# Memory layers and tropical layer in one stage: maxima from PSUM, distances on ScalarE, strip weights in one instruction; graph masks on VectorE; expert bias as one product per bank

### What does this kernel compute?

```python
# product-key memory (layer 8), x of b x n x 128, 8 heads, 2 x 128 keys
scores, idx = top_k(sim, 16)                       # of 128 keys, in each half
index = idx[0][..., :, None] + 128 * idx[1][..., None, :]
score = scores[0][..., :, None] + scores[1][..., None, :]
final_scores, pk_idx = top_k(score, 16)
final_indices = take_along_axis(index, pk_idx)     # rows of the tables
final_scores = softmax(final_scores)
k = einsum('bnhk,bnhkd->bnhd', final_scores, keys_table[ind])
v = einsum('bnhk,bnhkd->bnhd', final_scores, values_table[ind])
# ... causal attention over k and v, 8 heads, times Wo
# tropical layer (layer 4), 128 -> 512 features
t = max(x[:, None, :] + Wt[None, :, :], axis=-1) + bt
# ... convex and concave pieces of t, a gelu and a sigmoid branch, times Wd
# graph layers 3, 5, 7
att = where(adj > 0, e, NEG); att = softmax(att)
# experts (layers 1, 2, 6)
y = h @ W + b
```

### Which lines change?

- Tropical units: ScalarE's copy and the SBUF buffers `spread` are gone. VectorE reads the spread row in PSUM, in halves of 512 tokens, so a unit has four instructions of 512 columns where it had two of 1024. Three PSUM banks hold spread rows (before: two); the third was the bank `misc`, whose uses now share `q_bank` with the memory layer's.
- Rows of the final candidates: VectorE compared positions (800 columns), multiplied (800) and reduced (800). Now ScalarE writes the 16 x 50 differences of place and position in 16 instructions (`measure`), and one VectorE instruction compares with zero and multiplies, two rounds behind the rank of the candidates; the reduction stays.
- Strip weights: one instruction of 128 columns per quarter in place of four of 32.
- Rows of the next tile are copied out in round 27 in place of 28.
- Graph masks: VectorE's instruction in place of GpSimd's, between the normalisation and the copy of h.
- Experts' bias: one product of 512 columns opens the bank, in place of one of 128 columns at the end of each tile.

```diff
@@ graph layers
-                        pool.tensor_scalar(bias[k][:, :, :], adj_t[k][:, :, :], 0, mask_value, ALU.is_le,
-                                           ALU.mult).then_inc(s_bias, 1)
+                def make_bias(n, k):
+                    dve.wait_ge(s_adj[k], START + (n - k) * 8 + 16)
+                    dve.wait_ge(s_turn if over_rows else s_em, START + n * TILES)
+                    dve.tensor_scalar(bias[k][:, :, :], adj_t[k][:, :, :], 0, mask_value, ALU.is_le,
+                                      ALU.mult).then_inc(s_bias, 1)
...
                     if front:
                         norm(*front)
+                        make_bias(*front)
                         copy_h(*front)
@@ experts (layers 1, 2; the third product of layer 6 likewise)
+                    pe.matmul(down[j % 2][:, :], core.ones_row[:, :], b2[:, j % E, :, :].rearrange("o t d -> o (t d)"),
+                              start=True, stop=False)
                     for t in range(TILES):
                         o = down[j % 2][:, t * P:(t + 1) * P]
                         for f in range(F):
-                            pe.matmul(o, hidden[j % 2][f][:, t * P:(t + 1) * P], w2[:, j % E, f, :],
-                                      start=(f == 0), stop=False)
-                        last = pe.matmul(o, core.ones_row[:, :], b2[:, j % E, :], start=False, stop=True)
+                            last = pe.matmul(o, hidden[j % 2][f][:, t * P:(t + 1) * P], w2[:, j % E, f, :],
+                                             start=False, stop=(t == TILES - 1 and f == F - 1))
@@ memory and tropical
+    APART_AT = {at + 1: h for at, h in FINAL_AT.items()}
+    FIND_AT = {at + 2: h for at, h in FINAL_AT.items()}
-    WEIGH_AT, WEIGHED_AT, TURN_AT, ROWS_AT = 25, 26, 27, 28
+    WEIGH_AT, WEIGHED_AT, TURN_AT, ROWS_AT, FIRST_MIX_AT = 25, 26, 27, 27, 28
-    AHEAD = 2
+    AHEAD = 3
-        cast, misc = core.bank[5:7], core.bank[7]
+        cast, misc = core.bank[5:8], q_bank
@@ finals, VectorE
-                    dve.tensor_copy(pos_f[:, :], pos[:, :]).then_inc(s_final, 1)
-                    dve.tensor_tensor(same[:, :, :], places[:, :].unsqueeze(1).to_broadcast([P, K, CAND]),
-                                      pos_f[:, :].unsqueeze(2).to_broadcast([P, K, CAND]), ALU.is_equal).then_inc(s_final, 1)
-                    dve.tensor_tensor(same[:, :, :], same[:, :, :],
-                                      cand_row[:, h % HH, :].unsqueeze(1).to_broadcast([P, K, CAND]),
-                                      ALU.mult).then_inc(s_final, 1)
-                    dve.tensor_reduce(row_f[:, h, :], same[:, :, :], AX_X, ALU.add).then_inc(s_final, 1)
+                    dve.wait_ge(s_apart, START + T * H + h)
+                    dve.tensor_scalar(minus_pos[:, :], pos[:, :], -1.0, None, ALU.mult).then_inc(s_final, 1)
+
+                def find_rows(T, h):
+                    dve.wait_ge(s_apart, START + T * H + h + 1)
+                    dve.scalar_tensor_tensor(out=same[:, :, :], in0=apart[:, :, :], scalar=0.0,
+                                             in1=cand_row[:, h % HH, :].unsqueeze(1).to_broadcast([P, K, CAND]),
+                                             op0=ALU.is_equal, op1=ALU.mult).then_inc(s_found, 1)
+                    dve.tensor_reduce(row_f[:, h, :], same[:, :, :], AX_X, ALU.add).then_inc(s_found, 1)
@@ ScalarE
+                def measure(T, h):
+                    act.wait_ge(s_final, START + (n + 1) * FINAL)
+                    if n:
+                        act.wait_ge(s_found, START + (n - 1) * FOUND + 1)
+                    for r in range(K):
+                        last = act.activation(apart[:, r, :], places[:, :], ACT.Identity, bias=minus_pos[:, r:r + 1],
+                                              scale=1.0)
+                    last.then_inc(s_apart, 1)
...
-                def copies(n):
-                    act.wait_ge(s_max, START + n * TOGETHER + TOGETHER)
-                    for g in range(2):
-                        act.wait_ge(s_cast, START + n * 2 + g + 1)
-                        act.activation(spread[n % AHEAD][:, g * NODES:(g + 1) * NODES], cast[g][:, :],
-                                       ACT.Copy).then_inc(s_spread, 1)
@@ strip weights
-                    for b in range(TURNS):
-                        dve.tensor_tensor(mix[Q % 2][:, b:QROUNDS:TURNS, :, b * H:(b + 1) * H],
-                                          now[:, b, :, :].unsqueeze(3).to_broadcast(shape),
-                                          head_mask[:, :].unsqueeze(1).unsqueeze(1).to_broadcast(shape), ALU.mult
-                                          ).then_inc(s_mix, 1)
+                    dve.tensor_tensor(steps_of[Q % 2], now.unsqueeze(3).to_broadcast(shape),
+                                      head_mask[:, :].unsqueeze(1).unsqueeze(1).to_broadcast(shape), ALU.mult
+                                      ).then_inc(s_mix, 1)
@@ maxima
-                    for cc in range(TOGETHER):
-                            dve.scalar_tensor_tensor(out=acc[w % 2][:, cc, :], in0=spread[n % AHEAD][:, :],
-                                                     scalar=wt[:, c, d:d + 1], in1=acc[w % 2][:, cc, :],
-                                                     op0=ALU.add, op1=ALU.max).then_inc(s_max, 1)
+                    for g in range(2):
+                        dve.wait_ge(s_cast, START + n * 2 + g + 1)
+                        row = cast[(n * 2 + g) % AHEAD][:, :]
+                        for cc in range(TOGETHER):
+                            best_so_far = acc[w % 2][:, cc, g * NODES:(g + 1) * NODES]
+                                dve.wait_ge(s_max, START + ((n - 1) * 2 + g) * TOGETHER + cc + 1)
+                                dve.scalar_tensor_tensor(out=best_so_far, in0=row, scalar=wt[:, c, d:d + 1],
+                                                         in1=best_so_far, op0=ALU.add, op1=ALU.max).then_inc(s_max, 1)
@@ TensorE, casts
-                        pe.wait_ge(s_spread, START + n * 2 + g + 1)
-                        pe.matmul(cast[g][:, :], row, stacked[:, d // ROWS, g * NODES:(g + 1) * NODES],
+                        i = n * 2 + g
+                        if i >= AHEAD:
+                            pe.wait_ge(s_max, START + (i - AHEAD + 1) * TOGETHER)
+                        pe.matmul(cast[i % AHEAD][:, :], row, stacked[:, d // ROWS, g * NODES:(g + 1) * NODES],
                                   start=True, stop=True).then_inc(s_cast, 1)
```

More of the change, by code:

```diff
@@ L263, in _ @@
                                      adj[bass.ds(n, 1)].rearrange("a (t p) m -> p (a t) m", p=P)).then_inc(s_adj[k], 16)
[L265 to L275, removed]
-                        pool.tensor_scalar(bias[k][:, :, :], adj_t[k][:, :, :], 0, mask_value, ALU.is_le,
-                                           ALU.mult).then_inc(s_bias, 1)
             @block.vector
             def _(dve):
-                for s, c in ((s_em, TILES), (s_turn, TILES)):
+                for s, c in ((s_em, TILES), (s_turn, TILES), (s_bias, 1)):
                     dve.sem_inc(s, c)
@@ L722, in _ @@
             def _(sp):
-                for dst, src in ((w1, w1_in), (b1, b1_in), (w2, w2_in), (b2, b2_in)):
+                for dst, src in ((w1, w1_in), (b1, b1_in), (w2, w2_in),
+                                 (b2, b2_in.unsqueeze(2).to_broadcast([1, E, TILES, D]))):
                     sp.dma_start(dst[:], src).then_inc(s_w, 16)
@@ L929, in _ @@
                             pe.nop(nofuse=True)
+                            pe.matmul(third[c % 2][:, :], core.ones_row[:, :],
+                                      b3[:, c, :, :].rearrange("o t d -> o (t d)"), start=True, stop=False)
                             for t in range(TILES):
                                 o = third[c % 2][:, t * P:(t + 1) * P]
-                                pe.matmul(o, h2[c % 2][:, t * P:(t + 1) * P], w[:, 2, c, :], start=True, stop=False)
-                                last = pe.matmul(o, core.ones_row[:, :], b3[:, c, :], start=False, stop=True)
+                                last = pe.matmul(o, h2[c % 2][:, t * P:(t + 1) * P], w[:, 2, c, :],
+                                                 start=False, stop=(t == TILES - 1))
                             last.then_inc(s_3, 1)
@@ L2021, in batch_of, with use, chunk_uses, meuses @@
         return n if k % TURNS == offset and 0 <= n < NT * BATCHES else None
-    for slot, k in mem_rounds():
+    uses = {}
+    def use(*name):
+        uses[name] = len(uses)
+    def chunk_uses(w, s):
+        j, p = (w - 1) * CHUNKS + s // PIECES, s % PIECES
+        if p == 0:
+            if j:
+                use("out", j - 1)
+            use("classic", j)
+        if p == PIECES - 1:
+            use("gate", j)
+    def meuses(slot, k):
         if batch_of(slot, k, FLIP_AT) is not None:
-            q_use("flip", batch_of(slot, k, FLIP_AT))
+            use("flip", batch_of(slot, k, FLIP_AT))
@@ L2034, in memory_and_tropical @@
```

(61 more changed lines are left out.)

113 lines of the change are left out of this document (55 added, 58 removed).

### What did one profiled run look like?

The page is one execution under the profiler, slowest core; times in us unless marked ns, Lnnn a source line. Parts: engine busy times, 40 slices in busy tenths (PEclk is TensorE's granted clock), DMA queues, the critical chain, the costliest instruction groups (busy, mean ns, idle before and its releaser), DMA issues. The chain is left out here.

```text
span 25288.9 us, 337474 instructions
## 1 busy us (share of the span) xinstructions
PE 16573.3 (66%) x91305; PEld 11695.9 (46%) x91432; DVE 18250.6 (72%) x38638; ACT 11256.9 (45%) x19940; POOL 13400.0 (53%) x12518
## 2 busy tenths in 40 slices
PE   8979999999999834454555554555545555544444
PEld 5749999999999521132222231222232222332222
DVE  5548888888888359947888748888748888644442
ACT  2328888888888324532333322333422333411111
POOL 2216666666666110004777706777607777427776
PEclk9979999999999965565666665666665666655555
DMA  0012222222222000002333302333203333213333
GB/s 24 13 27 48 48 48 48 47 48 48 48 48 48 13 21 2 0 16 63 94 94 94 90 21 76 94 94 94 76 19 94 94 93 93 62 40 103 103 104 96
DMA packets 673495, 1507.89 MB, mean 60 GB/s; under 512 B 224402, under 2 KB 301207, under 8 KB 671388
## 3 DMA queue, kind: packets, MB, share of 16 engines
q0 software_dynamic: 524288, 1116.47, 18.3%
q1 hardware_dynamic: 148252, 380.32, 4.5%
HBM read 1482.72 MB, written 6.95 MB: 59 GB/s over the span
## 5 line engine op out<-in xcount | busy, mean ns | idle before, releaser
L2234 POOL DMA_INDIRECT fm_ring<-in_table,fm_rowsT x8192 | 8682.4, 1060 | 3094.5 <-issue 2476.8
L2435 DVE SCALAR_TENSOR_TENSOR fm_acc<-fm_spread,fm_wt,fm_acc 128x1024 f32<-128x1024 f32 x4064 | 5000.3, 1281 | 1221.5 <-ACT fm_spread L2603 1138.8
L1567 POOL DMA_INDIRECT f_from_src<-source_table,f_src_row x4096 | 4054.2, 990 | 2451.1 <-DVE f_src_row L1611 1226.4
L1820 PE MATMUL bank<-f_spread,f_is_low 128*128 128x320 f32 x32768 | 4937.4, 310 | 1.9
L1820 PEld LDWEIGHTS bank<-f_spread,f_is_low 128*128 128x128 f32 x32768 | 4811.8, 188 | 7.9 <-issue 7.7
L2772 PE MATMUL bank<-fm_ring,fm_mix 128*32 128x256 f32 x16384 | 1981.4, 571 | 3654.7 <-DMA fm_ring<-in_table,fm_rowsT 3599.9
L1756 ACT ACTIVATE f_is_low<-f_apart,f_one 128x512 fp32r<-128x512 f16 x4096 | 2966.7, 724 | 981.9 <-PE bank L1820 452.6
L2603 ACT ACTIVATE fm_spread<-bank 128x512 f32<-128x512 f32 x4096 | 2218.0, 595 | 2348.7 <-PE bank L2819 1454.2
L1701 DVE TENSOR_TENSOR f_spread<-f_parts,bank 128x1280 fp32r<-128x1280 f32 x2048 | 2923.0, 1476 | 13.7 <-PE bank L1820 13.7
L1750 ACT ACTIVATE f_apart<-f_numbers,f_minus_low 128x512 f16<-128x512 f16 x4096 | 2894.4, 707 | 13.8 <-DVE f_minus_low L1667 13.8
L2819 PE MATMUL bank<-fm_stacked,fm_choose 96*128 96x512 bf16 x4096 | 1965.2, 561 | 1181.3 <-ACT fm_spread L2603 1166.5
(11 more groups left out here) (390 smaller groups left out, 26478.0 us busy)
## 6 DMA issues: line engine op xcount, KB each, us to landing
f_low_row<-dst_bits SPq DMA_DIRECT2D x256, 512.0 KB
f_high_row<-dst_bits SPq DMA_DIRECT2D x256, 512.0 KB
fm_ring<-in_table,fm_rowsT POOLq DMA_INDIRECT x8192
g_adj<-in_adj SPq DMA_DIRECT2D x64, 1024.0 KB, 5.4
f_from_src<-source_table,f_src_row POOLq DMA_INDIRECT x4096
fm_stacked<-fm_parts SPq DMA_DIRECT2D x96, 64.0 KB, 2.0
f_w<-in_experts_w SPq DMA_DIRECT2D x4, 1152.0 KB
out<-x_resident SPq DMA_DIRECT2D x1, 4096.0 KB, 15.9
```

What stands on the lines that cost most here:

```text
L1567: pool.indirect_dma_start(out=from_src[k][:, c, :], out_offset=None, in_=scratch[0][:, :], in_offset=bass.IndirectOffsetOnAxis(ap=src_row[ ...
L1820: last = pe.matmul(region(b), is_low[r][:, b * P:(b + 1) * P], spread[c // TOGETHER % 2][:, q, c % TOGETHER, :, :].rearrange("p h f -> p ( ...
L2234: pool.indirect_dma_start(out=ring[k % RING][:, j, :], out_offset=None, in_=io["table"][:, :], in_offset=bass.IndirectOffsetOnAxis(ap=rows ...
L2435: dve.scalar_tensor_tensor(out=acc[w % 2][:, cc, :], in0=spread[n % AHEAD][:, :], scalar=wt[:, c, d:d + 1], in1=acc[w % 2][:, cc, :], op0= ...
```

### How fast was the old version?

| what | us or share |
|---|---|
| median of the runs | 25287.17 (25268.79 to 25292.87) |
| the profiled execution's own time | 25290.66 |
| its span | 25288.9 |
| busy: PE, DVE, ACT, POOL | 16573.3 (66%), 18250.6 (72%), 11256.9 (45%), 13400.0 (53%) |
| gathers of the memory layer, L2234, x8192 | 8682.4 busy, 1060 ns each |
| maxima, L2435, x4064 | 5000.3 busy, 1281 ns each |
| copies of spread rows, L2603, x4096 | 2218.0 busy, 595 ns each |
| graph masks, L276, x48 | 343.0 busy, 7146 ns each |

### What did the forecast say?

It took GpSimd to bound the mixed stages and VectorE the tropical stage alone. Terms of -420, +175, +30, -40, -20 and -10 summed to -285, giving 25005 us, range 24650 to 25370.

### What happened to the run time?

New time over old: 0.9599, so faster.

The kernel after takes 24266.58 us, median of 4 runs (24259.77 to 24275.45), against 25281.65 for the kernel before in the same series: a ratio of 0.9599 with a 95% interval of 0.9582 to 0.9615. The forecast was 25005 us in a range of 24650 to 25370. The direction was right; the gain is over three times the one forecast, and lies outside the range.

A forecast was written before the change was run, and what follows sets the result against it.

The forecast's parts named there:

- GpSimd is the limit of a mixed stage: Mixed stages: GpSimd sets the pace, waiting 20.3 us for TensorE in 3000 us, while VectorE waits 364.8 for spread rows.
- instructions with two SBUF inputs lengthen the gathers: Mixed stages: VectorE's two-SBUF-operand instructions, above all maxima, make gathers 1.09 us against 0.97; PSUM reads should leave GpSimd alone.
- The gain of a mixed stage: Gathers freed by maxima from PSUM: 130 to 150 us gained in each of three mixed stages, -420 us.
- the discount: Mixed stages: 250 us offered, 130 to 150 counted; bunched ranking, ScalarE's distances and the shared bank add waits.
- The strip weights: VectorE in a mixed stage: strip weights give back about 60 us, helping keep its work level.
- The cost of the halves: VectorE's maxima at 512 columns: a unit +0.42 us with overlap, +215 us for the 512 units of a stage.
- 40 us of waits: Tropical stage alone: some 40 us of VectorE's waits come off the +215, leaving +175.
- The slots without gathers at both ends of a mixed stage: Gatherless slots at both ends of the mixed stages: add 30 us.
- The masks: Graph masks without GpSimd's 7.1 us latency: about -40 us.
- The bias products: Experts' bias products in layers 1, 2 and 6: -20 us.
- The memory stage at the end: Last stage, which has no tropical work and gathers of 0.97 us: -10 us.
- The way to a slower time: VectorE becomes the mixed stages' limit: no gain there, +175 and +30 stay, about 25400 us; chance of slower 0.20.

### Why was the prediction right in direction and wrong in size?

The main cause of the gain of 1015 us is that GpSimd's gathers, which set the pace of the mixed stages, are no longer held up by VectorE's maxima. With the maxima from PSUM as the only edit, a gather fell from 1.09 to 0.99 us and each mixed stage from 3180 to 3051 us; with the same instructions of 512 columns on the SBUF copies it stayed at 1.08 us and 3190 us. That is some 385 us of the 618 that the three mixed stages lost. It has a price, 127 us in the tropical stage that runs alone, so the whole kernel took 25012.99 us with this edit, 311 less than the kernel before beside it. The other two causes gave 506 us together: contention from the other side, GpSimd's masks slowing VectorE (183 us), and the alternation of one-row and full products on TensorE (323 us). The time was 738 us under the forecast; the bias products account for 303 of that, the mixed stages for 228, the masks for 143 and the tropical stage alone for 58.

Step by step:

- **That GpSimd is the limit of a mixed stage, although VectorE is busier, was right.** It waited 20 us for TensorE in 2871 us of gathers before, and 58 in 2670 after.
- **That instructions with two SBUF inputs lengthen the gathers, and the one from PSUM does not, was right.** It was read from single gathers in the order of time and is now shown by a pair of kernels that differ only in where the row is read and in the ScalarE copy that this needs. The Trainium skill, in SBUF — State Buffer, section Who interferes with whom, states that a VectorE instruction with two SBUF inputs contends with a GpSimd instruction that reads SBUF. The traces agree: a gather that met only maxima took 1.246 us before and 0.945 after.
- **The gain of a mixed stage, 130 to 150 us, was mis-sized: it is 206.** The step that failed is the discount. 250 us were on offer, and almost half was struck off for fear that VectorE would become the limit. It did not: the gathers gave back 234 us, of which GpSimd lost only 38 to longer waits, and the stretch that they fill fell from 2871 to 2670 us. Maxima from PSUM gave 129 us a stage. Finding the candidates' rows with VectorE again costs 53 us a stage, and taking the third bank away costs 9; the passes had been booked only as room for VectorE, and the bank with no time of its own, though with the passes back the gathers took 0.986 us against 0.976, and GpSimd waited 85 us for TensorE to free the ring and not 58. Some 16 us are left for the strip weights, the earlier copy of rows and the joined bank; they were not tried one by one. The strip weights gave VectorE less room than the 60 us forecast, which was all that they had cost: they fell from 62 us for 496 instructions to 36 for 128. The three terms come from different base kernels and need not add up exactly.
- **The cost of the halves was put too high: +0.42 us a unit (one feature's row for two chunks, four maxima of 512 columns in place of two of 1024), less 40 us of waits, +175 us for the tropical stage alone. It is 0.23 us a unit, and +117.** The duration of one instruction was right (751 ns forecast, 743 measured). But VectorE starts one instruction before the last has ended: four take 2.73 us from start to end, not 4 x 0.74 = 2.97. The sum took the durations and allowed too little for that overlap. The 40 us of waits were missed the other way: VectorE's waits for spread rows in this stage fell only from 49 to 33 us.
- **The slots without gathers at both ends of a mixed stage were to add 30 us in all, and added nothing**: all but the gather stretch took 305 us a stage before and 304 after.
- **The masks were booked at -40 us and brought -183.** Only GpSimd's own 7.1 us of latency was seen. With the masks back on GpSimd the graph layers took what they had before, to within some 2 us a group. GpSimd's mask made VectorE's product of four elements last 3.93 us in place of 0.16 and the scaling of h behind it 2.92 us in place of 0.87, in 13 of the 16 graphs of layer 3. That is some 76 of the 86 us that this layer lost; both instructions lie ahead of the product with h. In layer 5 the mask met others: in its first group, which lost 12 us, the 16 instructions of the normalisation, the 16 that add the mask and the four that turn the sign of the row maxima took 9.6 us less in all (0.34 us each and not 0.63, 0.69 and not 0.87, 0.17 and not 1.32). Not all of those slowed have two tensors as inputs: the scaling and the normalisation read one.
- **The bias products were booked at -20 us and brought -323.** This is the largest miss of the sum. It was counted as three instructions fewer a bank. With four products of 128 columns one behind the other, ahead of the tiles' own, the gain stayed whole (layer 6 took 172 to 173 us a group, as with one product, and 224 to 230 before). The cost lay in the alternation: a one-row product and a full one took 0.83 us a tile in turns, and 0.27 + 0.25 us in runs. In layer 6 the granted clock of the experts' part also rose, from 0.74 to 0.96 of 2.4 GHz, so that more of it ran at the higher of the two levels. By the prices at that level, the 96 tiles of a group give 30 of the 58 us that the part lost, an estimate, and most of the rest goes with the clock; what made the clock rise stays open. In layer 2, which lost 80 us, the clock was 0.98 before and after, so there the gain is not the clock's. That the bias products gain was forecast, but by a reason, the number of instructions, that the runs refute. The Trainium skill, in TensorEngine Tiling (Array Packing), section Key Properties, states that a change of tiling mode drains TensorE. No run here shows the mode of these products; that they change it is a guess, and only the price of the alternation is shown.
- **The memory stage at the end, -10 us forecast, gave -9.** Its gathers took 0.969 us on average before, near the 0.945 of one that meets nothing, and so had little to win (0.963 after).
- **The way to a slower time, VectorE as the new limit of the mixed stages, did not come about.** VectorE waited 143 us for spread rows in the mixed stage after.

### What carries over to other kernels?

Look for the engine that never waits, not for the one with the highest busy share, and compare its instruction's mean with its shortest one: the surplus (here 0.14 of 1.09 us) has a cause on another engine, which the order of time names. Where GpSimd and VectorE run side by side, price every VectorE instruction with two SBUF inputs at what it does to GpSimd's gathers, and every long GpSimd instruction on SBUF at what it does to VectorE's, those with one input too; an operand moved to PSUM can pay even where it costs VectorE more instructions. On TensorE, put one-row bias products in a group of their own and not between full ones: here that was worth 323 us.

### What was not expected of the hardware?

- A product of 4 elements on VectorE lasted 3.93 us beside a GpSimd instruction of 7.08 us, 24 times its 0.16 us alone.
- Two kinds of fp32 product of 128 columns, over 1 row and over 128, started 0.42 us apart in turns, and about 0.25 to 0.27 us apart in runs of one kind.
- VectorE's instructions on 512 columns last 0.74 us but follow each other 0.68 us apart (5485.8 us busy for 8128 maxima), so splitting an instruction in two costs less than its fixed part suggests.
- ScalarE took 323 ns for an activation of 50 columns, 16 for each head (1910.7 us busy in all, nearly the 2218 us of copies that it was freed of). VectorE waited 49 us for them in a mixed stage, and yet the kernel that leaves them out took 53 us more there.
